# A graph network's second layer: the second operands of three VectorE instructions lie in PSUM

### Which function is being tuned?

```python
xs = x[start]
edge_inputs = jnp.concatenate([xs, x[end]], axis=1)
h = jax.nn.relu(edge_inputs @ We1 + be1)
e = jax.nn.sigmoid(h @ We2 + be2)
m = e * xs
m_sum = jax.ops.segment_sum(m, end, num_segments=n)
m_max = jax.ops.segment_max(m, end, num_segments=n)
...
node_inputs = jnp.concatenate([m_max, m_sum, x], axis=1)
h2 = jax.nn.relu(node_inputs @ Wn1 + bn1)
x_out = h2 @ Wn2 + bn2 + x
```

### What does the change do?

b of a tile (128 columns), the score's weights and a chunk's gates lie in PSUM. ScalarE copies the weights there once, and b of the next tile once per tile into one of two places; it writes the gates there directly. VectorE reads them there as second operands. The banks are those of layer 0's pair counts, allocated as one tensor of four banks.

```diff
--- before.py
+++ after.py
@@ -294,7 +294,6 @@
         pre = sb("pre", [P, SLOTS, H])
         act_w = sb("act_w", [P, SLOTS, H])
         z = sb("z", [P, SLOTS])
-        gate = sb("gate", [P, SLOTS])
         msg = sb("msg", [P, SLOTS, D])
         chunk_max = sb("chunk_max", [P, D])
         run_max = sb("run_max", [P, D])
@@ -339,12 +338,18 @@
 
 
 
-        ps_pairs = [psum(f"ps_pairs{h}", [P, 2 * BANK]) for h in range(2)]
+        ps_4 = psum("ps_4", [P, 4 * BANK])
+        ps_pairs = [ps_4[:, 2 * BANK * h:2 * BANK * (h + 1)] for h in range(2)]
         ps_acc = [psum(f"ps_acc{h}", [P, BANK]) for h in range(2)]
         ps_t = psum("ps_t", [P, BANK])
         ps_y = psum("ps_y", [P, BANK])
         ps_sum, ps_u, ps_h = ps_acc[0], ps_acc[1], ps_pairs[0]
         ps_idx = ps_t[:, 0:P].bitcast(BF16)
+
+
+        ps_b = ps_4[:, BANK:3 * BANK].rearrange("p (a w) -> p a w", a=2)[:, :, 0:H]
+        gate = ps_4[:, 3 * BANK:3 * BANK + SLOTS]
+        ps_we2 = ps_4[:, 4 * BANK - H:4 * BANK]
 
 
         s_passed = sem("s_passed")
@@ -450,6 +455,7 @@
         s_ew = [sem(f"s_ew{e}") for e in range(GROUP_PIECES)]
         s_el = sem("s_el")
         s_finished = sem("s_finished")
+        s_second = sem("s_second")
         s_pre = sem("s_pre")
         s_act = sem("s_act")
         s_mirror = sem("s_mirror")
@@ -1391,13 +1397,13 @@
             def pre_act(rows, i):
 
                 v.tensor_tensor(pre[:, :, :], rows[:, :, D:WROW],
-                                own_at(i, 0, H).to_broadcast([P, SLOTS, H]), ALU.add).then_inc(s_pre, 1)
+                                ps_b[:, bass.ds(i & 1, 1), :].to_broadcast([P, SLOTS, H]), ALU.add).then_inc(s_pre, 1)
 
             def weigh(w):
 
                 v.wait_ge(s_pre, w + 1)
                 v.scalar_tensor_tensor(out=act_w[:, :, :], in0=pre[:, :, :], scalar=0.0,
-                                       in1=bc_mid(we2_rows[:, :], SLOTS), op0=ALU.max, op1=ALU.mult).then_inc(s_act, 1)
+                                       in1=bc_mid(ps_we2, SLOTS), op0=ALU.max, op1=ALU.mult).then_inc(s_act, 1)
 
             def score(w):
 
@@ -1429,7 +1435,8 @@
 
             def first_chunk(i, before):
 
-                wait_alone(v, s_own, i * 16 + 16)
+
+                wait_alone(v, s_second, i + 2)
                 wait_alone(v, s_el, i * 16 + 16)
                 pre_act(early_rows_of(i, 0), i)
 
@@ -1673,6 +1680,11 @@
                         act.wait_ge(s_el, 16 * i)
                     load_early(i, i)
 
+            def copy_b(i):
+
+                act.activation(ps_b[:, bass.ds(i & 1, 1), :], own[:, bass.ds(i & 3, 1), 0:H], ACT.Copy
+                               ).then_inc(s_second, 1)
+
             def gate_of(w):
                 act.wait_ge(s_z, w + 1)
                 act.activation(gate[:, :], z[:, :], ACT.Sigmoid, bias=be2_col[:, 0:1]).then_inc(s_gate, 1)
@@ -1696,10 +1708,12 @@
                 if before_it is not None:
                     hidden(before_it)
                 gate_of(before + 2)
+                if next_it is not None:
+                    wait_alone(act, s_own, i * 16 + 32)
+                    copy_b(i + 1)
                 if own_next or early_next:
                     wait_alone(act, s_finished, i)
                 if own_next:
-                    wait_alone(act, s_own, i * 16 + 32)
                     load_own(i + 2, (i + 2) & 3)
                 if early_next:
                     wait_alone(act, s_el, i * 16 + 16)
@@ -1711,6 +1725,9 @@
                 if next_it is not None:
                     gate_of(before + n)
 
+            act.activation(ps_we2, we2_rows[:, :], ACT.Copy).then_inc(s_second, 1)
+            act.wait_ge(s_own, 16)
+            copy_b(0)
             walk = Walk(act, "walk_act")
             gate_of(0)
             gates(0, None, False, False, 1)
```

### Where does the old version spend its time?

How to read it: one execution, slowest core, us unless ns; L and a number is a source line. 1 busy time by engine, 2 the same in 40 slices (tenths; PEclk the granted TensorE clock), 3 DMA queues, 4 the chain that set the end, 5 groups by cost and what they waited for, 6 DMA issues and landing times.

```text
span 7898.6 us, 108922 instructions
## 1 busy us (share of the span) xinstructions
PE 3852.8 (49%) x24783; PEld 3390.1 (43%) x24784; DVE 4371.6 (55%) x9411; ACT 1828.5 (23%) x3642; POOL 4121.7 (52%) x3884
## 2 busy tenths in 40 slices
PE   0007667777777770144444444444444444445442
PEld 0006556666666670133333333343434444444441
DVE  5776555555555560255555555555555555555552
ACT  4106555555555560000000000000000000000000
POOL 5234334444444447555656555555555555555545
PEclk9999888888888885555555555555555555555555
DMA  6100112222222224322222222222222322223221
GB/s 208 33 20 18 31 35 82 84 78 81 78 80 81 80 86 148 96 77 76 78 79 78 78 75 80 80 81 80 80 79 79 83 79 82 81 79 85 80 80 30
DMA packets 402220, 611.88 MB, mean 77 GB/s; under 512 B 191933, under 2 KB 274979, under 8 KB 402107
## 3 DMA queue, kind: packets, MB, share of 16 engines
q0 software_dynamic: 182688, 377.75, 17.7%
q1 hardware_dynamic: 150357, 130.12, 5.1%
q10 hardware_dynamic: 69094, 103.21, 4.4%
HBM read 470.99 MB, written 118.43 MB: 75 GB/s over the span
## 4 chain that ended last, share of the span: by engine, by line
PE 28%; issue 24%; DVE 16%; another core or an unknown queue 16%; DVEq 8%; ACT 6%; ACTq 1%; POOL 1%; SPq 0%; DMA 0%; POOLq 0%
PE ps_pairs L1772 8%; PE ps_acc L1780 7%; PE ps_acc L1750 5%; ACT counts_f L1591 4%; DVE act_w L1399 4%; PE ps_acc L1849 3%; DVE chunk_max L1415 3%; DVEq L1393 2%; DVE msg L1410 2%; DVEq L1410 1%; DVE pre L1393 1%; DVE z L1405 1%; DVEq L1475 1%; PE ps_y L1866 1%
## 5 line engine op out<-in xcount | busy, mean ns | idle before, releaser
L566 POOL DMA_INDIRECT counts_f<-hA_table,stage x2496 | 2577.4, 1033 | 1962.7 <-issue 752.1
L1750 PE MATMUL ps_acc<-msg,ident 128*128 128x64 f32 (+1 forms) x4974 | 1271.6, 430 | 1201.6 <-DVE msg L1410 995.6
L1750 PEld LDWEIGHTS ps_acc<-msg,ident 128*128 128x128 f32 x4974 | 1121.2, 326 | 1352.0 <-DVE msg L1410 823.8
L1591 ACT ACTIVATE counts_f<-ps_pairs 128x784 bf16<-128x784 f32 x1568 | 1261.9, 823 | 1009.6 <-PE ps_pairs L1772 600.5
L1772 PE MATMUL ps_pairs<-hot 128*128 128x196 bf16 x6272 | 895.5, 271 | 623.3 <-ACT counts_f L1591 314.0
L1780 PE MATMUL ps_acc<-pieces_f,counts_f 128*128 128x192 bf16 x9604 | 1110.1, 260 | 5.5 <-issue 2.9
L1780 PEld LDWEIGHTS ps_acc<-pieces_f,counts_f 128*128 128x128 bf16 x9604 | 960.4, 141 | 9.8 <-issue 5.8
L1393 DVE TENSOR_TENSOR pre<-counts_f,own 128x512 f32 (+1 forms) x854 | 591.5, 693 | 673.6 <-issue 430.7
L1772 PEld LDWEIGHTS ps_pairs<-hot 128*128 128x128 bf16 x6272 | 571.6, 104 | 772.3 <-issue 736.1
L1678 ACT ACTIVATE gate<-z,be_col 128x4 f32<-128x4 f32 x854 | 253.3, 297 | 2619.5 <-DVE z L1405 2125.8
L1245 DVE TENSOR_TENSOR hot<-val,iota_lo 128x2048 bf16<-128x2048 bf16 x392 | 480.3, 1225 | 631.4 <-PE ps_pairs L1772 464.6
(11 more groups left out here) (239 smaller groups left out, 3291.3 us busy)
## 6 DMA issues: line engine op xcount, KB each, us to landing
early_rows<-extra_f SPq DMA_DIRECT2D x196, 384.0 KB
counts_f<-early_rows ACTq DMA_DIRECT2D x98, 768.0 KB
counts_f<-hA_table,stage POOLq DMA_INDIRECT x2496
counts_f<-counts_f SPq DMA_DIRECT2D x78, 288.0 KB
own<-own_rows ACTq DMA_DIRECT2D x98, 128.0 KB
extra_f<-hA_table,estage POOLq DMA_INDIRECT x624
hA_table<-node ACTq DMA_DIRECT2D x98, 96.0 KB
sorted_rows<-srt SPq DMA_DIRECT2D x14, 252.0 KB, 2.6
```

The costliest lines, as they stand in the source:

```text
L566: return pool.indirect_dma_start(to, None, table, bass.IndirectOffsetOnAxis(ap=idx, axis=axis))
L1591: act.activation(counts[:, c, nodes, :].rearrange("p (b h) t -> p b (h t)", h=2), ps_pairs[g & 1][:, :].rearrange("p (b w) -> p b w", b=BA ...
L1750: return pe.matmul(ps_sum[:, 0:D], ident[:, :], rows, start=False, stop=False, skip_group_check=True)
```

### How fast was the old version?

| | before |
|---|---|
| time, median of three runs | 7920.3 us (7914.06 to 7921.18) |
| profiled execution: its own time, its span | 7900.27 us, 7898.6 us |
| TensorE busy, weight loads | 3852.8 us (49%), 3390.1 us (43%) |
| VectorE busy | 4371.6 us (55%) |
| ScalarE busy | 1828.5 us (23%) |
| GpSimd busy | 4121.7 us (52%) |
| chain that ended last | TensorE 28%, issue 24%, VectorE 16%, another core or an unknown queue 16% |

### What was expected?

Layer 1 was taken as VectorE's chunk loop beside GpSimd's gathers, meeting once per tile. Of 232 us gather excess, three quarters (175 us) goes and 80% of that (140 us) comes off, giving 7780 us, range 7690 to 7905.

### What happened to the run time?

Change in run time: +2.6%.

The kernel after takes 8134.99 us (median of 9 runs, 8084.16 to 8161.58) against 7919.75 us of the kernel before beside it: ratio 1.0259, 95% interval 1.0233 to 1.0286. (Ratios here are taken from all runs of both kernels, and differ a little from the quotient of the medians.) The change costs about 215 us where 140 us of gain were forecast. Layer 1's gathers run from 3221.1 to 7741.8 us of the span before and from 3261.7 to 7962.9 us after, so 181 us of the loss lie in layer 1. Another 41 us lie ahead of it, and no run tells what they come from: on one later chip, two kernels with the change and the same work up to there reached layer 1's first gather at 3236.7 and 3211.0 us. TensorE's granted clock in layer 1 is 0.50, the 1.2 GHz level, before and after, so the clock has no part in it.

A forecast was written before the change was run, and what follows sets the result against it.

The forecast's parts named there:

- 140 us of gain: Whole kernel: 80% of the 175 us that layer 1's gathers were to lose comes off the time; faster had chance 0.76.
- VectorE's instructions with two SBUF operands hold up gathers: Layer 1's chunk loop: GpSimd waits until such an instruction ends, so gathers average 1033 ns, not 940; 232 us excess.
- 175 us of GpSimd's time: Layer 1's gathers: three quarters of the 232 us excess goes; small maxima and copies keep SBUF operands or another mode.
- a PSUM operand costs VectorE nothing: VectorE's big chunk instructions: a PSUM operand seems free, from 224 ns with PSUM against 225 without, at only 64 columns.
- the forecast's way to a slower kernel: VectorE's loop: 0.06 us on three instructions, 854 chunks, costs 154 us; GpSimd's ring wait lengthens; 8074 us; slower 0.12.
- ScalarE's copies cost nothing: Each tile: one added ScalarE copy of 128x128 was claimed to be small, where ScalarE has slack; no time given.
- the gathers' run is one leg of each tile's cycle, and most of what it loses should come off: Layer 1's tile cycle: GpSimd's gathers are on the path, so 80% of 175 us, 140 us, comes off.
- ScalarE's start 3 us after the last gather of a run: Tile's end: ScalarE's h2T, idle 18.55 us, starts 3 us after that gather ends; taken as sign GpSimd is on the path.
- GpSimd's restart after TensorE: Tile's cycle: GpSimd restarts after about 12.5 us idle, only when TensorE frees ring places; taken as sign of the path.

### Why was the prediction wrong?

The main cause: the change took away a brake on GpSimd. With VectorE's operands in SBUF a gather that started beside a large VectorE instruction was held until it ended (1.36 us instead of 0.95), which in VectorE's chunk loop kept gathers at two in 2.92 us, 1.46 us apart. With the operands in PSUM they come every 1.25 us in the loop too, and gathers as dense as that hold up VectorE's sequencer and the signals it waits for. Of VectorE's register, branch and semaphore instructions, which mostly take well under 0.1 us, 1286 took over 0.30 us after the change and 645 before; in layer 1 these slow ones add up to 909 us instead of 433. What shows it is the kernel with all PSUM operands in which GpSimd writes 288 columns of a spare tile ahead of each gather, so that gathers start 1.52 us apart: 52 slow instructions and 7170.21 us, ratio 0.9069 to the kernel before, where the change alone gives 1.0259. Whether the lost brake makes the whole difference between the two kernels' hold-up is open, as told at the end of this part.

Point by point:

- That VectorE's instructions with two SBUF operands hold up gathers was right, and the size nearly so: 175 us of GpSimd's time were forecast, 216 us came off (2577.4 to 2361.3 us). In the kernel before, gathers that started 0.3 us ahead of the weighted product's end took 1.14 us on average, those 0.6 us ahead of it 1.40 us. No gather of layer 1 takes over 1.007 us after the change; 1.493 us was the longest before. With the operands read from SBUF again, and all else of the change kept, the gathers' mean was 1037 ns again and the time that of the kernel before (ratio 1.0001). The Trainium skill, page "SBUF — State Buffer", section "Who interferes with whom", says that a VectorE instruction with two SBUF inputs contends with a GpSimd instruction that reads SBUF; the trace agrees, for a gather reads its row numbers there and took up to 0.55 us longer (1.493 against 0.946). The Trainium skill's same section also tells of a probe in which tensor_tensor did not stall DMA and infers a reason; for these gathers the measurement says otherwise.
- That a PSUM operand costs VectorE nothing was right at full size too: 686, 680 and 417 ns for the sum, the weighted product and the message, where it was 693, 685 and 420. Of the forecast's way to a slower kernel, the first half, 0.06 us on each of the three, did not happen, and the second half, a longer wait of GpSimd for the ring, did. That its 8074 us came near the measured time was luck.
- That ScalarE's copies cost nothing was right: the kernel that kept them and read SBUF took 7434.9 us beside 7437.49.
- The step that failed is "the gathers' run is one leg of each tile's cycle, and most of what it loses should come off", 80% of it by the forecast. It rested on ScalarE's start 3 us after the last gather of a run and on GpSimd's restart after TensorE. The first was read rightly as a time and wrongly as a cause. ScalarE's input was TensorE's product, ended by the profile 17 us earlier, and needed none of those gathers' rows. A releaser that the profile could not name ("remote", 18.55 us) was given the nearest neighbour in time as its name. The trace's semaphore records have the true one: TensorE's own signal for that product stands at 5069.89 us, 17.1 us after the matmul's end and 0.02 us ahead of ScalarE's start. What came with the gathers' end was the end of a hold-up. The second, GpSimd's restart once TensorE had freed places, was read rightly, and spoke against the step: GpSimd, idle for 12.5 us until places came free, would with shorter gathers only reach that wait sooner. The runs say the opposite of that step: the kernel before became 5.4% faster when its gathers were spread out by 64 columns written ahead of each and GpSimd did 493 us more.
- Of GpSimd's gain nothing arrived. Its wait for free ring places in the layer grew, in all from 1180 to 1578 us, the part that ended at TensorE's sequencer from 504.1 to 874.2 us:

Waits of GpSimd in layer 1, before (3400 to 7800 us) and after (3400 to 8000 us):

```profile
POOL counts_f L566 <- issue: 700.8, 2271, 2.9
POOL counts_f L566 <- PE ps_acc L1750: 676.2, 59, 16.5
POOL counts_f L566 <- PEq L1895: 504.1, 54, 18.2
```

```profile
POOL counts_f L572 <- PEq L1912: 874.2, 181, 17.3
POOL counts_f L572 <- issue: 711.9, 2171, 3.3
POOL counts_f L572 <- PE ps_acc L1767: 703.3, 60, 16.7
```

How far the hold-up goes depends on more than the mean spacing: the kernel before, and the changed kernel with 64 columns written ahead of each gather, both have 1.34 us, with 645 and 1209 slow instructions. The first has its short spacings at the tiles' ends, where VectorE has little to do, the second in the loop as well; that this is the whole difference was not tried. A rival is left here. With ten gathers begun in the 12.5 us ahead, 68% of VectorE's sequencer instructions in layer 1 are slow after the change and 57% with the 64 columns added, but 36% in the kernel before and 24% in that kernel with the 64 columns. And with the weights alone put back into SBUF the kernel kept 1018 slow instructions and a ratio of 1.0197, with the gathers 1.31 us apart. So reads from PSUM may make VectorE more open to the hold-up while gathers are dense; what is shown is that they cost nothing at 1.52 us apart. Nor was it shown by what path a gather's issue reaches VectorE's sequencer or TensorE's signals.

### What carries over to other kernels?

A lock between two engines can be a useful brake: before it is taken away, ask what the freed engine will do faster and whom that will meet. Where the profile names no releaser, a neighbour in time is no cause; change the neighbour's pace alone and see. If an engine issues gathers back to back while others stall without a named reason, spread them out and try more than one spacing: it costs one small instruction per gather. Here 64 columns gave 5.4% to the old kernel and next to nothing to the new (ratio 1.0193 instead of 1.0232), and 288 columns made the new one 11% faster.

### What did the runs show of the hardware?

- While GpSimd's indirect DMAs were issued every 1.25 us, many of VectorE's register operations took 0.7 to 1.5 us instead of 45 to 70 ns, and TensorE's signal of finished matmuls came 9.3 us late in one place after the change, 12.5 and 17.1 us late in two places before it (by the matmuls' modelled ends). At 1.52 us apart 52 slow instructions were left in the whole kernel, at 1.95 us 38.
- SyncE was held up too: of its 467 register and branch instructions in layer 1, 150 took over 0.30 us before the change and 152 after, and 15 at 1.52 us apart. Of GpSimd's 857 none did, before or after.
- The bytes did not matter: rows of 256 instead of 768 bytes left 1200 slow instructions.
- The same kernel took 7437, 7886, 7907 and 7920 us on different chips; on the quickest, the form that reads SBUF had 377 slow instructions instead of 645.
